# Gate logits from raw rows in groups of four tiles, rows normalised after the gather, and attention's opening and end re-ordered

**Profiler page.** How to read it: one execution, slowest core, us unless ns; L and a number is a source line. 1 busy time by engine, 2 the same in 40 slices (tenths; PEclk the granted TensorE clock), 3 DMA queues, 4 the chain that set the end, 5 groups by cost and what they waited for, 6 DMA issues and landing times.

```text
span 1483.3 us, 30180 instructions
## 1 busy us (share of the span) xinstructions
PE 1256.0 (85%) x8674; PEld 1039.3 (70%) x8675; DVE 917.3 (62%) x2305; ACT 723.7 (49%) x1864; POOL 751.8 (51%) x614
## 2 busy tenths in 40 slices
PE   2719999999468999999999999999855539999997
PEld 2718888888355767777776777777644528888886
DVE  6483444444348787878777777777747664444443
ACT  3433333433246766666666666666613333333332
POOL 7715677776124343434344444434418416777775
PEclk9999999999779999999999999999995559999999
DMA  8543444444463416070423417060016444444444
GB/s 288 180 128 56 72 75 76 72 75 65 137 143 87 99 44 142 2 170 12 126 58 80 104 31 153 0 157 14 1 50 192 118 131 66 72 75 75 75 72 58
DMA packets 95364, 134.71 MB, mean 91 GB/s; under 512 B 17296, under 2 KB 61072, under 8 KB 95312
## 3 DMA queue, kind: packets, MB, share of 16 engines
q1 hardware_dynamic: 62912, 78.95, 20.6%
q0 software_dynamic: 27264, 37.82, 15.8%
q10 hardware_dynamic: 5136, 17.30, 3.8%
HBM read 72.16 MB, written 61.88 MB: 90 GB/s over the span
## 4 chain that ended last, share of the span: by engine, by line
PE 63%; DVE 16%; issue 6%; ACT 6%; DMA 4%; POOL 2%; SPq 1%; POOLq 0%; ACTq 0%; DVEq 0%; PEldq 0%
PE psum L73 14%; PE psum L75 12%; PE psum L74 12%; PE psum L1323 6%; DVE negmax L1218 5%; ACT p_rows L1127 5%; PE psum L677 4%; PE psum L1335 4%; PE psum L604 3%; PE psum L1262 3%; PE psum L671 2%; PE psum L597 2%; DVE p_rows L1151 2%; PE psum L1270 1%; DVE xf L577 1%
## 5 line engine op out<-in xcount | busy, mean ns | idle before, releaser
L1151 POOL TENSOR_SCALAR p_rows<-p_rows,factor 128x128 f32<-128x128 f32 (+3 forms) x256 | 273.4, 1085 | 413.8 <-DVE factor L1227 413.8
L1127 ACT ACTIVATE p_rows<-psum,negmax 128x512 f32<-128x512 f32 (+3 forms) x512 | 263.2, 533 | 127.2 <-DVE negmax L1218 127.2
L1218 DVE TENSOR_REDUCE negmax<-psum 128x1 f32<-128x512 f32 (+3 forms) x512 | 209.2, 479 | 50.8 <-PE psum L1270 50.8
L701 ACT ACTIVATE h<-psum 128x512 f32<-128x512 f32 x142 | 84.8, 597 | 318.4 <-PE psum L75 318.4
L727 DVE TENSOR_TENSOR xt_lo<-psum,xt_hi 128x256 fp32r<-128x256 f32 x142 | 60.3, 424 | 253.9 <-ACT xt_hi L705 252.0
L415 POOL DMA_INDIRECT xg<-moe_xf,ids x142 | 140.2, 987 | 124.4 <-DVE ids L583 68.8
L1323 PE MATMUL psum<-ident,p_rows 128*128 128x128 f32 x1280 | 167.4, 279 | 26.7 <-ACT p_rows L1127 23.7
L1323 PEld LDWEIGHTS psum<-ident,p_rows 128*128 128x128 f32 x1280 | 148.2, 143 | 44.0 <-ACT p_rows L1127 23.6
L73 PE MATMUL psum<-w_hi,ht_lo 128*128 x568 | 170.6, 300 | 0.2
L74 PE MATMUL psum<-w_lo,ht_hi 128*128 x568 | 158.7, 279 | 0.0
L75 PE MATMUL psum<-w_hi,ht_hi 128*128 x568 | 158.6, 279 | 0.0
(11 more groups left out here) (168 smaller groups left out, 2810.6 us busy)
## 6 DMA issues: line engine op xcount, KB each, us to landing
staged<-in_w ACTq DMA_DIRECT2D x32, 512.0 KB, 3.8
q_rows<-q_rows_d SPq DMA_DIRECT2D x64, 192.0 KB, 5.0
k_rows<-k_rows_d SPq DMA_DIRECT2D x64, 192.0 KB, 5.6
q_rows_d<-xn_or_qk SPq DMA_DIRECT2D x45, 256.0 KB
moe_xf<-xf SPq DMA_DIRECT2D x16, 512.0 KB, 4.4
k_rows_d<-qk_hi SPq DMA_DIRECT2D x30, 256.0 KB
x_rows<-in_x SPq DMA_DIRECT2D x4, 1024.0 KB, 14.0
x_after_first<-x_rows SPq DMA_DIRECT2D x4, 1024.0 KB, 8.8
```

Of the source, the lines that this page charges most:

```text
L1127: last = act.activation(m.rows_of(h)[:, IN_ROWS[i]:IN_ROWS[i] + (i + 1) * P], s[:, AT_QUERY[i]:AT_QUERY[i] + (i + 1) * P], ACT.Exp, bias=m ...
L1151: last = eng.tensor_scalar(m.rows_of(h)[:, cut], m.rows_of(h)[:, cut], m.factor[h % 2][:, i:i + 1], None, ALU.mult)
L1218: dve.tensor_reduce(m.negmax[:, i, h % GH:h % GH + 1], s[:, AT_QUERY[i]:AT_QUERY[i] + (i + 1) * P], AX.X, ALU.max, negate=True).then_inc(s ...
```

**Old kernel.**

| what | value |
|---|---|
| time, median of three runs | 1486.85 us (1485.17 to 1492.29) |
| the profiled execution: its time, its span | 1485.1 us, 1483.3 us |
| busy PE, DVE, ACT, POOL | 1256.0, 917.3, 723.7, 751.8 us |
| stretch 40 to 60 us (first mixture's logits): busy PE, DVE, ACT, POOL of 20 us | 20.00, 9.16, 10.54, 13.88 us |
| the same: share of the transfer engines, rate | 0.78, 241 GB/s |
| stretch 1140 to 1160 us (second mixture's logits): busy PE, granted clock | 19.75 of 20 us, 0.50 |
| chain of waits: load of the second batch's rows in attention's opening | begins at 430.41 us, takes 8.43 us |
| chain of waits: last six output additions of attention | begin at 1094.35, 1096.55, 1098.74, 1100.94, 1103.14 and 1105.33 us |
| chain of waits: first gathered rows, first and second mixture | issued at 106.28 and 1209.54 us, 3.06 and 2.90 us to land |

**Computes.**

```python
x = x + 0.5 * ffn(layernorm(x))
x = x + attention(layernorm(x))       # 16 heads, causal, d_k 16, d_v 64
x = x + 0.5 * ffn(layernorm(x))       # the same weights again

def ffn(x):                           # a mixture of 8 experts, 2 per token
    rn = layernorm(x) * gamma + beta  # x is already normalised once
    probs = softmax(rn @ gate.T)      # 8 logits per token
    rw, sel = top_k(probs, 2)
    y_e = gelu(x @ w1_e.T) @ w2_e.T   # for the two chosen experts
    return sum(rw_e * y_e)
```

**Change tried.** The logits no longer wait for the normalised rows. TensorE transposes the raw rows, four tiles to a PSUM bank, in eight groups; ScalarE copies each bank (512 columns) out; the gate times gamma, padded to 32 columns, is the stationary operand and a transposed tile moves, each tile of a group into its own 32 partitions of a bank; VectorE copies the 128x128 result, and TensorE transposes it back to tokens. VectorE subtracts mean times the column sums of the gate and multiplies by the two inverse deviations on the logits. The rows that are stored for the gathers are the raw ones, with the mean and the inverse deviation as two more columns (266 instead of 264), and VectorE normalises each gathered tile in place before TensorE transposes it. The raw stores and the copy into the sums are issued as soon as the rows are there. ScalarE issues the next weight load after a chunk's high part instead of before it, and takes the exponential after the ninth chunk. GpSimd takes the second power by quarters: eight powers instead of five. In attention the load of the second batch's rows stands between the first and the second half of the first projections, and these second halves are staged in other tiles. At its end the output products have a PSUM bank each, and two of them stand between the last two pairs of heads.

```diff
@@ -246,8 +255,9 @@
 
     CH = 1024
     NCH = E * WE // CH
-    EARLY = (3, 4, 5, 6)
-    BEFORE_X = 6
+    EARLY = (2, 3, 4, 6)
+    GROUPS_AT = {1: (0, 1), 2: (2, 3), 4: (4, 5), 6: (6, 7)}
+    EXP_AT = 8
 
     def __init__(self, core, mem, tag, sums):
         nc, self.c, self.m = core.nc, core, mem
...
@@ -311,15 +327,15 @@
             sp.dma_start(sum_d[SPARE:ROWS, :].rearrange("(b p) c -> p b c", p=P),
                          c.zero_row[:, 0:C].unsqueeze(1).to_broadcast([P, 2, C])).then_inc(self.sum_started, 16)
         rows = self.xf_d[0:N, :].rearrange("(t p) c -> p t c", p=P)
-        for g in range(NT // 4):
-            sp.wait_ge(self.xf_ready, 4 * (g + 1))
-            sp.dma_start(rows[:, 4 * g:4 * g + 4, 0:C], self.m.xf[g % XF][:]).then_inc(self.xf_stored[g % XF], 16)
+        there = self.sums[0][0:N, :].rearrange("(t p) c -> p t c", p=P)
+        quarters = [slice(q * NT // c.QUARTERS, (q + 1) * NT // c.QUARTERS) for q in range(c.QUARTERS)]
+        for q, cut in enumerate(quarters):
+            sp.wait_ge(c.x_rows[q], 16)
+            sp.dma_start(rows[:, cut, 0:C], c.x[:, cut, :]).then_inc(self.rows_stored, 16)
+        for cut in quarters:
+            sp.dma_start(there[:, cut, :], c.x[:, cut, :]).then_inc(self.sum_started, 16)
         sp.wait_ge(self.comb_ready, 1)
-        sp.dma_start(rows[:, :, C:XW], self.m.logits[:]).then_inc(self.comb_stored, 16)
-        there = self.sums[0][0:N, :].rearrange("(t p) c -> p t c", p=P)
-        for q in range(c.QUARTERS):
-            cut = slice(q * NT // c.QUARTERS, (q + 1) * NT // c.QUARTERS)
-            sp.dma_start(there[:, cut, :], c.x[:, cut, :]).then_inc(self.sum_started, 16)
+        sp.dma_start(rows[:, :, C:XW], self.m.extra[:]).then_inc(self.comb_stored, 16)
         for sum_d in self.sums[1:]:
             zeros = c.zero_row[:, 0:C].unsqueeze(1).to_broadcast([P, NT, C])
             sp.dma_start(sum_d[0:N, :].rearrange("(t p) c -> p t c", p=P), zeros).then_inc(self.sum_started, 16)
@@ -337,33 +353,33 @@
             act.dma_start(m.staged[n % STAGED][:], src[:, c * self.CH:(c + 1) * self.CH])\
                .then_inc(self.staged_in[n % STAGED], 16)
 
-        def leave_psum(t):
-
-            q = t % 4
-            act.wait_ge(self.xf_in_psum, t + 1)
-            if t >= 4:
-                act.wait_ge(self.scored, t - 3)
-            act.activation(m.xt4[q][:], self.c.bank[q][:, 0:C], ACT.Copy).then_inc(self.xgt_ready, 1)
+        def leave_psum(g):
+
+            if g >= 2:
+                act.wait_ge(self.scored, g - 1)
+            for k in range(KC):
+                act.wait_ge(self.x_in_psum, KC * g + k + 1)
+                act.activation(m.xt4[g % 2][:, k, :], self.c.bank[2 * (g % 2) + k], ACT.Copy).then_inc(self.xt_ready, 1)
 
         for n in range(STAGED - 1):
             load(n)
         for n in range(2 * self.NCH):
-            if self.BEFORE_X <= n < self.BEFORE_X + NT // 4:
-                for t in range(4):
-                    leave_psum(4 * (n - self.BEFORE_X) + t)
+            w, c = (m.w1, n) if n < self.NCH else (m.w2, n - self.NCH)
+            act.wait_ge(self.staged_in[n % STAGED], 16 * (n // STAGED + 1))
+            act.activation(w[0][:, c * self.CH:(c + 1) * self.CH], m.staged[n % STAGED][:], ACT.Copy)\
+               .then_inc(self.hi_done, 1)
             if n + STAGED - 1 < 2 * self.NCH:
                 if n:
                     act.wait_ge(self.lo_done, n)
                 load(n + STAGED - 1)
-            w, c = (m.w1, n) if n < self.NCH else (m.w2, n - self.NCH)
-            act.wait_ge(self.staged_in[n % STAGED], 16 * (n // STAGED + 1))
-            act.activation(w[0][:, c * self.CH:(c + 1) * self.CH], m.staged[n % STAGED][:], ACT.Copy)\
-               .then_inc(self.hi_done, 1)
+            for g in self.GROUPS_AT.get(n, ()):
+                leave_psum(g)
+            if n == self.EXP_AT:
+                act.wait_ge(self.shifted, 1)
+                act.activation(m.ex[:], m.logits[:], ACT.Exp).then_inc(self.ex_ready, 1)
 
     def scalar(self, act):
         self.act_split(act)
-        act.wait_ge(self.shifted, 1)
-        act.activation(self.m.ex[:], self.m.logits[:], ACT.Exp).then_inc(self.ex_ready, 1)
         m = self.m
         for t in range(NT):
             g, at = t // HOT_T, slice(t % HOT_T * TOPK, (t % HOT_T + 1) * TOPK)
...
@@ -386,6 +402,12 @@
                 pool.wait_ge(self.hi_done, n + 1)
                 pool.tensor_tensor(w[1][:, cut], m.staged[n % STAGED][:], w[0][:, cut].bitcast(F32), ALU.subtract)\
                     .then_inc(self.lo_done, 1)
+
+        def again(q):
+
+            cut = slice(q * NT // c.QUARTERS, (q + 1) * NT // c.QUARTERS)
+            pool.wait_ge(self.var2_ready, q + 1)
+            pool.tensor_tensor(m.rstd2[:, cut], m.var2[:, cut], c.minus_half[:, cut], ALU.pow).then_inc(self.rstd2_ready, 1)
 
         pool.iota(m.landed[:], pattern=[[16, (NS + 1) // 2], [0, 2]], base=16, channel_multiplier=0)\
             .then_inc(self.landed_counted, 1)
@@ -398,12 +420,11 @@
             cut = slice(q * NT // c.QUARTERS, (q + 1) * NT // c.QUARTERS)
             pool.wait_ge(self.var_ready, q + 1)
             pool.tensor_tensor(m.rstd[:, cut], m.var[:, cut], c.minus_half[:, cut], ALU.pow).then_inc(self.rstd_ready, 1)
-        low_parts(range(done, done + 2))
-        pool.wait_ge(self.var_ready, c.QUARTERS + 1)
-        pool.tensor_tensor(m.rstd2[:], m.var2[:], c.minus_half[:], ALU.pow).then_inc(self.rstd_ready, 1)
-        low_parts(range(done + 2, 2 * self.NCH))
-        for p in range(XF):
-            pool.wait_ge(self.xf_stored[p], 16 * (NT // 4 // XF))
+            if q:
+                again(q - 1)
+        again(c.QUARTERS - 1)
+        low_parts(range(done, 2 * self.NCH))
+        pool.wait_ge(self.rows_stored, 16 * c.QUARTERS)
         pool.wait_ge(self.comb_stored, 32)
         pool.wait_ge(self.ids_ready, 1)
 
@@ -452,6 +473,27 @@
         m, c, bank = self.m, self.c, self.c.bank
         s = Steps(dve, self.dve_step)
         quarter = NT // c.QUARTERS
+
+        def second(q):
+
+            cut = slice(q * quarter, (q + 1) * quarter)
+            dve.wait_ge(self.rstd_ready, q + 1)
+            s.did(dve.tensor_tensor(m.rr[:, cut], m.rstd[:, cut], m.rstd[:, cut], ALU.mult))
+            s.settle()
+            s.did(dve.tensor_tensor(m.rr[:, cut], m.rr[:, cut], m.mv[:, 1, cut], ALU.mult))
+            s.settle()
+            dve.tensor_scalar(m.var2[:, cut], m.rr[:, cut], EPS, None, ALU.add).then_inc(self.var2_ready, 1)
+
+        def leave_psum(q):
+
+            for g in range(q * GROUPS // c.QUARTERS, (q + 1) * GROUPS // c.QUARTERS):
+                dve.wait_ge(self.scored, g + 1)
+                if g >= 2:
+                    dve.wait_ge(self.by_token, g - 1)
+                dve.tensor_copy(m.by_expert[g % 2][:], bank[4 + g % 2][:, 0:P]).then_inc(self.by_expert_ready, 1)
+
+        dve.wait_ge(self.fixed_done, 1)
+        dve.tensor_copy(m.fixed[:], bank[5][:, 0:2 * E].rearrange("p (a e) -> p a e", e=E)).then_inc(self.fixed_ready, 1)
         for q in range(c.QUARTERS):
             dve.wait_ge(c.x_rows[q], 16)
             cut = slice(q * quarter, (q + 1) * quarter)
@@ -462,22 +504,11 @@
                 s.did(dve.bn_aggr(m.mv[:, :, t], m.stats[:, t % (NT // 2), :]))
             s.settle()
             dve.tensor_scalar(m.var[:, cut], m.mv[:, 1, cut], EPS, None, ALU.add).then_inc(self.var_ready, 1)
-        for t in range(NT):
-            g, q = t // 4, t % 4
-            if t % quarter == 0:
-                dve.wait_ge(self.rstd_ready, t // quarter + 1)
-            if q == 0 and g >= XF:
-                dve.wait_ge(self.xf_stored[g % XF], 16 * (g // XF))
-                dve.wait_ge(self.xf_in_psum, 4 * (g - XF + 1))
-            dve.tensor_scalar(m.xf[g % XF][:, q, :], c.x[:, t, :], m.mv[:, 0, t:t + 1], m.rstd[:, t:t + 1],
-                              ALU.subtract, ALU.mult).then_inc(self.xf_ready, 1)
-            if t == quarter:
-                dve.wait_ge(self.rstd_ready, c.QUARTERS)
-                s.did(dve.tensor_tensor(m.rr[:], m.rstd[:], m.rstd[:], ALU.mult))
-                s.settle()
-                s.did(dve.tensor_tensor(m.rr[:], m.rr[:], m.mv[:, 1, :], ALU.mult))
-                s.settle()
-                dve.tensor_scalar(m.var2[:], m.rr[:], EPS, None, ALU.add).then_inc(self.var_ready, 1)
+            if q:
+                second(q - 1)
+                leave_psum(q - 1)
+        second(c.QUARTERS - 1)
+        leave_psum(c.QUARTERS - 1)
         self.route(dve, s)
         self.dve_tiles(dve)
 
@@ -493,11 +524,16 @@
             return ap[:, :].unsqueeze(2).to_broadcast(te)
 
         experts = c.e_iota[:].unsqueeze(1).to_broadcast(te)
+        dve.wait_ge(self.fixed_ready, 1)
+        do(dve.tensor_copy(m.extra[:, :, E], m.mv[:, 0, :]))
+        do(dve.tensor_copy(m.extra[:, :, E + 1], m.rstd[:]))
```

(134 more changed lines are left out.)

**Estimate beforehand.** The prediction took the openings' TensorE transposes and gate products, and attention's end, to set the end where the change acts. Gains of 17 + 23 - 3 + 6 + 4, less 4 for normalisation, made 43 us: 1444 us, range 1424 to 1467.

**After the run.** The edit cost 2.0% of the run time.

The changed kernel takes 1516.16 us (median of four runs, 1514.94 to 1518.56) against 1488.21 us for the kernel before (four runs, 1485.17 to 1492.29). The ratio is 1.0195 with an interval of 1.0171 to 1.0219, so the change makes the kernel about 2% slower.

The account below looks back on a forecast made before the run.

Parts of the forecast that it names:

- it just fits: Expert rounds: each round's added normalisation, about 0.33 us on VectorE, fits between scaled result and transposes; 4 us charged over both mixtures.
- The other side: Expert rounds: the normalisation does not fit, costing 0.4 us in 142 rounds, 57 us; about 1497 us; slower by over 0.5%: 0.03.
- 47 us won elsewhere: Gains set against the 57 us loss: both openings 17 and 23, less 3 for the logits, attention's end 6, earlier load 4.
- The openings up to the logits: Both mixtures' openings: TensorE begins with raw rows, so the first ends 17 us earlier, the second some 23 us earlier.
- eight groups of 4.4 us on TensorE: Openings: eight transposes 2.1 us, gate products 2 us, back transpose 0.3 us a group; 35 us for eight.
- The sixteen products of a group: Openings: a group's sixteen short gate instructions on TensorE, estimated at 2 us.
- all further work on the logits: Openings: extra work on the logits takes back 1.5 us in each, 3 us in the sum.
- GpSimd's work off the path: GpSimd's three further powers, like the earlier stores, were thought to stay off the path; nothing charged.
- 10 us that did not come: Attention: 6 us gained at its end and some 4 us from the earlier load.
- The end: Attention's end: six additions 2.2 us apart, each holding the only bank; the change gains 6 us there.
- The earlier load of the second batch: Attention: loading the second batch's rows earlier gains some 4 us.

**Why the prediction was wrong.**

Forecast were 1444 us, 43 us faster; measured were 1516 us, 28 us slower. The main cause is one wait. TensorE's transposes of a gathered tile now wait for a normalisation that VectorE begins only when it has scaled the result of TensorE's own last products of the round before. It lengthens a round from 3.56 to 3.93 us, and the rounds of both mixtures by 52 us. With that one operation and its wait added to the kernel before, and nothing else, the time went from 1485 to 1542 us. In the changed kernel, with the normalisation moved ahead of the scaled result and every operation kept, it went to 1467 us; with the same work done and not waited for, to 1460 us.

**The step that failed: "it just fits".** The prediction set the end of the scaled result, 254.56 us, plus 0.33 us against the start of the transposes' weight load, 255.09 us, and charged 4 us for both mixtures. Two things were wrong with it. The normalisation in place took 0.41 us, not the 0.33 us of the row it was taken from; by the same sum it would still have ended at 254.97 us, in time. The moment to meet was the wrong one: 255.09 us is when the array came to the transposes, while TensorE's instruction stream comes to their wait about 0.8 us earlier, 0.3 to 0.5 us behind the start of a round's hidden products (the kernel before, rounds between 130 and 360 us). In the round of the changed kernel that was looked at, the stream came to this point at 250.06 us and its next instruction is recorded at 250.96 us, when the normalisation (250.50 to 250.91 us) had ended. What stands behind in the stream, among it two loads of a weight offset into a register and the address arithmetic of 18 products, then came late. Between 130 and 360 us, in the 31 of 58 rounds in which TensorE sat idle over 0.1 us ahead of the next hidden products, those products begin 3.20 us on average after the end of the normalisation (standard deviation 0.14 us), and the gap is 0.43 us on average. So the transposes show no wait, and the loss stands half a round later as "issue". That the wait costs 0.36 us a round is shown by the experiments; that it does so through the instruction stream's lead is read from the records of the trace and was not tested by a run of its own.

**The other side was named with the right price.** The prediction's strongest way to the slower side was that the normalisation doesn't fit and costs 0.4 us in each of 142 rounds, 57 us. It cost 52 us in the changed kernel, and 57 us in the kernel before with that operation alone. A slower kernel was given a chance of 3%, and this should have been the main case: the margin of 0.2 us hung on one row of another operation and on the wrong moment. The time that went with it, 1497 us, was still 19 us too low, mostly because it counted 47 us won elsewhere, where 18.5 us were.

**The openings up to the logits: the size was right, partly by luck.** Forecast were 17 and 23 us, from eight groups of 4.4 us on TensorE that would end near 49 us; measured were 19.5 and 22.8 us. That TensorE need not wait for normalised rows holds. But TensorE did not set the end. The sixteen products of a group took 0.64 to 1.08 us, where 2 us were put in; TensorE waited up to 4.35 us for VectorE, which takes the moments and copies the results, and even so TensorE was done at 40.46 us in the first opening. The logits then waited 6.6 us for three operations of VectorE, two copies and a multiplication, that took 2.1 to 2.5 us each beside GpSimd's splitting; 1.5 us had been charged for all further work on the logits. So two errors nearly cancelled: 8.5 us too much on TensorE, and some 5 us too little on VectorE.

**The openings behind the logits: a term that was missing.** The prediction charged 1.5 us each for further work on the logits, and put GpSimd's work off the path. From the logits to the first gather it is 11.4 and 12.3 us longer than before. Before the change, TensorE's long work on the logits gave GpSimd the time to split the weights; after it, the splitting runs beside VectorE's choice of experts, and operations of 0.43 us take 2.0 to 2.5 us. The stretch from the exponential to the chosen mask grew from 8.5 us in both openings to 18.8 and 21.1 us; with GpSimd held back there, it fell to 7.8 us. That did not bring the first gather forward in the first opening (98.59 us against 98.23 us), because the splitting, moved behind the mask, stretched the operations there. The Trainium skill, page "SBUF — State Buffer", section "Who interferes with whom", says that VectorE and GpSimd share a pair of ports, that a VectorE instruction with two SBUF inputs contends with a GpSimd instruction that reads SBUF, and that reductions never do. The trace agrees: element-wise operations with two SBUF inputs took 2.46 and 2.00 us beside GpSimd's splitting, and a reduction between them 0.42 us. Of the 42 us that were won ahead of the logits, 24 us went back behind them, 23 us of that in this stretch of the two openings.

**Attention: 10 us that did not come.** From the last addition of the first mixture to the second mixture's first load of weights it is 727.36 us before and 727.46 us after. The end did get shorter, from 22.96 to 19.70 us between its last turning of probabilities and that load, 3.3 us where 6 us were forecast. The earlier load of the second batch gave none of its 4 us: it took the load out of the chain of waits, but, counted from the first mixture's last addition, the scores of the first three pairs of heads came 0.3 to 0.5 us later than before, those of the fourth pair 0.65 us earlier, and those of the fifth pair within 0.02 us of their old time. So another path stood close behind the load. The chain of waits of the changed kernel shows which: it runs through the store and the load of key rows (6.55 and 5.49 us) to the first pair's scores, and from pair to pair through ScalarE's exponentials. Most of the fourth pair's lead went in its own scores, which took 1.78 us at a mean granted clock of 0.58 (mostly 1.2 GHz), where they had taken 1.23 us at 1.00 (2.4 GHz). Why the first three pairs came later stays open. The 3.3 us of the end were eaten by small delays, about 1 us at each of three places further on, whose cause was not looked for.

The sum of what happened: 19.5 + 22.8 us won ahead of the logits, 23.7 us lost behind them, nothing in attention, 52.0 us lost in the rounds: 33.5 us slower in the profiled executions, 28 us in the medians.

**What to carry to other kernels.**

Before work is put between a transfer and the engine that bounds a loop, find where that engine's instruction stream stands, and not where its array stands; an operation that waits for the bounding engine's own last result closes a loop, and a later place in another engine's order can cost more than the work. Here an operation of 0.4 us cost 0.36 us a round behind the scaled result, and 0.03 us ahead of it. When a stage is shortened, look at what ran beside it: the work that it had hidden moves on to the next stage, and meets its engine there.

**What the runs showed of the hardware that was not expected.**

A late wait on TensorE need not show where it is. In the changed kernel the transposes that wait have no gap ahead of them, and the gap of 0.42 us stands at "issue" ahead of the next round's first product. The line of that round's offset in the view by line, in a stretch of one round (PEldq is the weight loads' sequencer; minimum, median and maximum ns):

```profile
L710 PEldq TENSOR_LOAD <-woff x1: 561/561/561, 252.9 to 252.9; - x1
```

One load of an offset into a register took 561 ns. Over all rounds the mean on this line is 435 ns, and 304 ns on the line of the second weight; before the change it was 313 ns on both. What a load takes goes with when it falls: in the changed kernel 83 of the 284 loads began within 0.45 us of the start of a gather on GpSimd and took 0.52 us on average, and the other 201 took 0.31 us; before the change 21 began so, and took 0.43 us, and the other 263 took 0.30 us. So the late wait also moved this load beside GpSimd's gathers; with it the two loads of a round took 0.11 us more (435 and 304 ns against twice 313 ns), a part of the 0.36 us. The records of all six kernels agree, but no run tested it alone. With the arithmetic behind it, such a load is hidden as long as the stream is ahead of the array.

VectorE's small operations feel GpSimd by kind: copies of 32 columns took 2.1 and 2.3 us, and multiplications of 256 columns 2.5 us, each up to about the end of a low part of GpSimd, while a reduction of 256 columns kept its 0.42 us. With GpSimd's splitting held back until the mask, so that it worked from 58.18 to 70.30 us, two operations of 256 columns that read PSUM kept theirs, 0.42 us each at 63.95 and 64.40 us.

Products that use 32 columns of the array, each on columns of its own, followed one another faster than transposes on all 128. In the first opening sixteen such instructions with 128 moving columns took 0.64 us right behind eight transposes with 128 moving columns that took 1.04 us, and at another place 1.08 us behind transposes that took 1.92 us: 0.04 and 0.07 us an instruction against 0.13 and 0.24 us. The Trainium skill, page "TensorEngine Tiling (Array Packing)", allows up to four tiles at once for 32 columns and fewer; the ratio of 3.3 to 3.6 in these rows agrees, though transposes are not the same instructions and no run put the same products on shared columns.
